# The second attention's side work moved between its four stretches, with the residual kept in DRAM

**Profiler page.** How to read it: one execution, slowest core, us unless ns; L and a number is a source line. 1 busy time by engine, 2 the same in 40 slices (tenths; PEclk the granted TensorE clock), 3 DMA queues, 4 the chain that set the end, 5 groups by cost and what they waited for, 6 DMA issues and landing times.

```text
span 4385.7 us, 59116 instructions
## 1 busy us (share of the span) xinstructions
PE 3312.0 (76%) x21180; PEld 1748.2 (40%) x21180; DVE 2759.3 (63%) x6518; ACT 1540.9 (35%) x3108; POOL 1747.1 (40%) x2542
## 2 busy tenths in 40 slices
PE   5558876788768877688776887678886788778876
PEld 3323443343434444344343443344343443434324
DVE  6844584856749566584656747486583856749437
ACT  2214333333324433233333333333333333324342
POOL 2621262633526244261533515354261633526216
PEclk8779898899979998799888999889997898979887
DMA  2022101121020210202102111112101121020210
GB/s 61 1 60 65 37 4 37 34 65 37 3 64 7 65 37 3 70 1 65 37 3 71 39 39 28 37 34 65 37 3 37 34 65 37 3 70 1 71 24 10
DMA packets 96908, 160.62 MB, mean 37 GB/s; under 512 B 13904, under 2 KB 33232, under 8 KB 95568
## 3 DMA queue, kind: packets, MB, share of 16 engines
q1 hardware_dynamic: 94704, 155.76, 14.1%
q10 hardware_dynamic: 1888, 0.84, 0.1%
HBM read 81.05 MB, written 58.72 MB: 32 GB/s over the span
## 4 chain that ended last, share of the span: by engine, by line
PE 33%; DVE 27%; POOL 15%; issue 11%; ACT 7%; DMA 5%; SPq 1%; POOLq 0%; ACTq 0%; DVEq 0%; another core or an unknown queue 0%
DVE NM L1474 8%; POOL HQ L756 4%; PE PS L1003 3%; PE PS L814 3%; DMA BIG<-content_parts_d 3%; PE PS L1076 3%; PE PS L1138 3%; PE PS L849 3%; PE PS L944 2%; PE PS L850 2%; POOL SC L750 2%; ACT XN L1226 2%; DVE ST L1380 2%; PE PS L1135 2%; PE PS L832 2%
## 5 line engine op out<-in xcount | busy, mean ns | idle before, releaser
L1214 ACT ACTIVATE BIG<-PS 128x512 f32<-128x512 f32 (+3 forms) x1536 | 701.7, 489 | 1006.6 <-PE PS L850 1002.5
L1474 DVE TENSOR_REDUCE NM<-PS 128x1 f32<-128x512 f32 (+3 forms) x1536 | 798.8, 546 | 126.4 <-PE PS L835 93.2
L832 PE MATMUL PS<-BIG 128*128 128x512 f16 (+3 forms) x1536 | 486.2, 351 | 314.6 <-DVE NM L1474 226.8
L849 PE MATMUL PS<-BIG 128*128 128x512 f16 (+3 forms) x1536 | 519.6, 346 | 121.6 <-ACT BIG L1214 51.3
L680 POOL TENSOR_SCALAR_AFFINE_SELECT BIG<-BIG 128x512 f32<-128x512 f32 x256 | 181.8, 710 | 905.3 <-ACT BIG L1214 904.9
L1003 PE MATMUL PS<-WGU_hi,SC 128*128 128x352 f16 x2048 | 489.0, 330 | 60.6 <-DVE SC L1581 43.5
L850 PE MATMUL PS<-QX,KX 128*128 128x512 f16 (+3 forms) x1536 | 515.7, 343 | 0.0
L706 POOL TENSOR_TENSOR SC<-SC 128x512 f32<-128x512 f32 x128 | 162.1, 1266 | 770.3 <-DVE SC L1642 770.3
L832 PEld LDWEIGHTS PS<-BIG 128*128 128x128 f16 x1536 | 150.1, 99 | 577.8 <-DVE NM L1474 427.8
L750 POOL TENSOR_TENSOR SC<-SC 128x352 f16<-128x352 f32 x256 | 238.6, 932 | 336.8 <-DVE SC L1418 326.5
L814 PE MATMUL PS<-BIG,VB 128*32 128x512 f32 (+3 forms) x3072 | 354.9, 537 | 20.9 <-POOL BIG L680 20.8
(11 more groups left out here) (213 smaller groups left out, 6009.0 us busy)
## 6 DMA issues: line engine op xcount, KB each, us to landing
BIG<-rope_parts_d SPq DMA_DIRECT2D x192, 256.0 KB, 4.0
rope_parts_d<-SC SPq DMA_DIRECT2D x128, 256.0 KB, 2.4
BIG<-content_parts_d SPq DMA_DIRECT2D x128, 128.0 KB, 5.6
XU<-n_L_attn_a_hidden_states SPq DMA_DIRECT2D x8, 1024.0 KB, 6.4
content_parts_d<-SC SPq DMA_DIRECT2D x64, 128.0 KB, 2.6
XV<-XU SPq DMA_DIRECT2D x8, 1024.0 KB, 5.6
out_y<-XV SPq DMA_DIRECT2D x8, 1024.0 KB, 4.5
content_parts_d<-CLQ SPq DMA_DIRECT2D x32, 128.0 KB, 2.6
```

Of the source, the lines that this page charges most:

```text
L832: last = mm(o[:, 0:w], q[:, s, qt * P:(qt + 1) * P], kk[:, s, k0:k1], start=True, stop=not diagonal)
L849: mm(o[:, 0:q1 - q0], kk[:, s, kt * P:(kt + 1) * P], q[:, s, q0:q1], start=True, stop=False)
L1214: ac.activation(PT[:, n % 2, s, 0:q1 - q0], ring(u, kind)[:, 0:q1 - q0], ACT.Exp, scale=SCALE_B).then_inc(e_done, 1)
L1474: ve.tensor_reduce(out, o[:, 0:k1 - k0], AX.X, ALU.max, negate=True).then_inc(m_done, 1)
```

**Old kernel.**

| | before |
|---|---|
| time, median of 3 | 4372.32 us (4372.05 to 4387.54) |
| profiled execution, its own time | 4387.45 us |
| its span | 4385.7 us |
| PE / DVE / POOL / ACT busy | 76% / 63% / 40% / 35% |
| mean granted TensorE clock | 0.878 of full |
| instructions | 59116 |

**Computes.**

```python
    x = L0_attn_a_hidden_states
    x = x + attn_a(layernorm(x))
    x = x + ffn(layernorm(x))
    x = x + attn_b(layernorm(x))
    x = x + ffn(layernorm(x))

def ffn(x):                                   # fp4_linear rounds both operands in blocks of 16
    gate = fp4_linear(x, w_gate)              # 256 -> 704
    y = fp4_linear(x, w_up)
    return fp4_linear(silu(gate) * y, w_down) # 704 -> 256

def attn_b(x):
    kv_c = rmsnorm(x @ W_kv) * g_kv           # 64 wide
    q_c = x @ W_q                             # 128 wide
    k = concat(heads(kv_c @ W_kdec), rope(heads(x @ W_krope)))
    q = concat(heads(q_c @ W_qdec), rope(heads(q_c @ W_qrope)))
    att = softmax(causal(q @ k.T * scale))
    return (att @ heads(kv_c @ W_vdec)) @ W_o
```

**Modification.** In the loop the side tasks stand as follows (tiles of the feed-forward in brackets):

| stretch | before | after |
|---|---|---|
| one | own maxima; out projection, project 2nd group, back feed-forward (8) | out projection, project 2nd group, first attention |
| two | project 3rd group, first attention | project 3rd group, front feed-forward (8) |
| three | project 4th group, front feed-forward (3) | project 4th group, latents, back feed-forward (4) |
| four | front feed-forward (5), latents, project first group | project first group, back feed-forward (4); maxima of the next batch's first group |

The residual rows of the next batch are written to DRAM in stretch four and read into XV in stretch one of the next turn, in place of a copy from XU to XV in stretch two. The output is stored two tiles at a time in stretches three and four, in place of one store in stretch two. A feed-forward that is cut in two takes moments, normalisation and the rounding of its input for its own tiles. In the last batch the back feed-forward of the batch before has 2, 4 and 2 tiles in stretches one to three.

```diff
-XU_FIRST, XV_FIRST = 3, 8
+FRONT_FF = {1: tuple(range(NT))}
+BACK_FF = {2: (0, 1, 2, 3), 3: (4, 5, 6, 7)}
+LAST_FF = {0: (0, 1), 1: (2, 3, 4, 5), 2: (6, 7)}
-def group_steps(g):
+def group_steps(maxima, ahead):
...
-    steps = [("M", i) for i in range(n_x if g == 0 else 0)] + [("N", 0)]
+    steps = [("M", i) for i in range(n_x if maxima else 0)] + [("N", 0)]
...
-        while g < 3 and x < n_x and x * (n_e - E_ALONE - E_LAST) < n_x * (i + 1 - E_ALONE):
+        while ahead and x < n_x and x * (n_e - E_ALONE - E_LAST) < n_x * (i + 1 - E_ALONE):
...
-T_STEPS, T_TIMES = zip(*(group_steps(g) for g in range(4)))
-def ff_times(tiles, first, alone):
-    ev, n = [], 2 * len(tiles)
-    at = {}
-    if first:
-        pair = [1.7, 2.7]
-        k0 = 4.2
-        ev += [(0.0, "moments", 0), (1.15, "norm", 0)]
-    else:
-        k0 = 0.8
-    t = k0
+GROUP_STEPS = {(m, x): group_steps(m, x) for m in (False, True) for x in (False, True)}
+def ff_times(tiles, base, alone):
+    ev, n, h0, p0 = [], 2 * len(tiles), 2 * base, base // 2
+    at, pair = {}, [1.7, 2.7]
+    ev += [(0.0, "moments", p0), (1.15, "norm", p0)]
+    t = 4.2
...
-        if first and k in (1, 5):
+        if k in (1, 5):
             pair.append(t)
-            t += 1.0
-    if first:
-        for p in range(4):
-            ev += [(pair[p], "pair", p), (pair[p] + 0.2, "pairscale", p), (pair[p] + 0.9, "pairpool", p),
-                   (pair[p] + 1.4, "xt", p), (pair[p] + 1.5, "xtcopy", p)]
+            t += 1.0 if len(pair) <= len(tiles) // 2 else 0.0
+    for p in range(len(tiles) // 2):
+        ev += [(pair[p], "pair", p0 + p), (pair[p] + 0.2, "pairscale", p0 + p), (pair[p] + 0.9, "pairpool", p0 + p),
+               (pair[p] + 1.4, "xt", p0 + p), (pair[p] + 1.5, "xtcopy", p0 + p)]
...
+        residual_d = nc.dram_tensor("residual_d", (NB, P, NT * C), F32, kind="Internal").ap()
...
-        OUT_B, LATENTS, ATT_A = ("out_b", (), 10.5), ("latents", (), 24.0), ("att_a", (), 54.0)
-        XU_PARTS, XV_PARTS = [(tuple(range(n)), tuple(range(n, NT))) for n in (XU_FIRST, XV_FIRST)]
+        def maxima_done(maxima, kind, i):
+            return i + 1 + (G * NCH if kind == "X" and maxima else 0)
+        OUT_B, LATENTS, ATT_A = ("out_b", (True,), 10.5), ("latents", (), 24.0), ("att_a", (), 54.0)
         def project_group(g, beside=True):
             return ("project", (g, beside), 14.5)
-        def feed_forward(xb, tiles, first, alone=False):
-            return ("ff", (xb, tiles, first, alone), ff_times(tiles, first, alone)[1])
+        def feed_forward(xb, tiles, base=0, alone=False, summed=False):
+            return ("ff", (xb, tiles, base, alone, summed), ff_times(tiles, base, alone)[1])
         def tasks(n, old, new):
-            if n == 0:
-                return ([OUT_B] if old else []) + [project_group(1)] + \
-                    ([feed_forward(XV, XV_PARTS[0], True)] if old else [])
-            if n == 1:
-                return ([feed_forward(XV, XV_PARTS[1], False)] if old and XV_PARTS[1] else []) + \
-                    [project_group(2)] + ([ATT_A] if new else [])
-            if n == 2:
-                return [project_group(3)] + ([feed_forward(XU, XU_PARTS[0], True)] if new else [])
-            return [feed_forward(XU, XU_PARTS[1], False), LATENTS, project_group(0)] if new else []
+            todo = [OUT_B] if n == 0 and old else []
+            if n < 3 or new:
+                todo.append(project_group((n + 1) % 4))
+            if new:
+                if n == 0:
+                    todo.append(ATT_A)
+                if n in FRONT_FF:
+                    todo.append(feed_forward(XU, FRONT_FF[n]))
+                if n == 2:
+                    todo.append(LATENTS)
+            if old:
+                back = BACK_FF if new else LAST_FF
+                if n in back:
+                    todo.append(feed_forward(XV, back[n], len(FRONT_FF.get(n, ())) if new else 0, False, n == 0))
+            return todo
...
-                stretch = T_TIMES[group][-1] / sum(STRETCH[task] * length for task, _, length in todo)
-                stretch = min(stretch * (LAST_STRETCH if group == 3 else 1.0), MOST_STRETCH)
+            if isinstance(group, tuple) and todo:
+                times = GROUP_STEPS[group[1:]][1]
+                stretch = min(times[-1] / sum(STRETCH[task] * length for task, _, length in todo), MOST_STRETCH)
...
-            run_phase(eng, 2, None, [feed_forward(XU, range(NT), True, True)], library)
+            run_phase(eng, 2, None, [feed_forward(XU, tuple(range(NT)), 0, True)], library)
             run_phase(eng, 3, None, [LATENTS, project_group(0, False)], library)
             for n in range(4):
-                run_phase(eng, 4 + n, n, tasks(n, False, True), library)
+                run_phase(eng, 4 + n, (n, n == 0, True), tasks(n, False, True), library)
             with eng.Fori(1, NB - 1):
                 for n in range(4):
-                    run_phase(eng, 8 + n, n, tasks(n, True, True), library)
+                    run_phase(eng, 8 + n, (n, False, True), tasks(n, True, True), library)
             for n in range(4):
-                run_phase(eng, 12 + n, n, tasks(n, True, False), library)
-            run_phase(eng, 16, None, [OUT_B, feed_forward(XV, range(NT), True, True)], library)
+                run_phase(eng, 12 + n, (n, False, n < 3), tasks(n, True, False), library)
+            run_phase(eng, 16, None, [("out_b", (False,), 10.5), feed_forward(XV, tuple(range(NT)), 0, True, True)], library)
...
-            def store_y(b):
-                sp.dma_start(y[bass.ds(b, 1), :, :].rearrange("a (t p) c -> p (a t) c", p=P), XV[:, :, :])\
-                  .then_inc(stored, 16)
-                sp.wait_ge(stored, 16)
+            def store_y(b, tiles):
+                t0, t1 = tiles[0], tiles[-1] + 1
+                sp.dma_start(y[bass.ds(b, 1), P * t0:P * t1, :].rearrange("a (t p) c -> p (a t) c", p=P),
+                             XV[:, t0:t1, :]).then_inc(stored, 16)
+            def store_back(b, tiles, base=0):
+                for j in range(0, len(tiles), 2):
+                    sp.wait_ge(d_added, base + j + 2)
+                    store_y(b, tiles[j:j + 2])
+                sp.wait_ge(stored, 16 * (len(tiles) // 2))
+            def park(b):
+                sp.dma_start(residual_d[bass.ds(b, 1), :, :].rearrange("a p n -> p (a n)"),
+                             XU[:, :, :].rearrange("p t c -> p (t c)")).then_inc(parked, 16)
+            def fetch(b):
+                sp.dma_start(XV[:, :, :].rearrange("p t c -> p (t c)"),
+                             residual_d[bass.ds(b, 1), :, :].rearrange("a p n -> p (a n)")).then_inc(fetched, 16)
...
             def group_phase(p, n, old, new, b):
                 extras()
-                if n == 1:
+                if n == 0:
                     if old:
-                        if XV_PARTS[1]:
-                            sp.wait_ge(d_added, len(XV_PARTS[1]))
-                        store_y(b - 1)
-                    sp.dma_start(XV[:, :, :], XU[:, :, :]).then_inc(moved, 16)
-                    sp.wait_ge(moved, 16)
+                        fetch(b - 1)
                     if new:
                         load_x(b + 1)
+                if n == 3 and new:
+                    park(b + 1)
                 if n < 3 or new:
                     stack((n + 1) % 4)
+                back = (BACK_FF if new else LAST_FF) if old else {}
+                if n in back:
+                    base = len(FRONT_FF.get(n, ())) if new else 0
+                    store_back(b - 1, back[n], base)
+                if n == 3 and not new:
+                    fetch(b)
+                    sp.wait_ge(fetched, 16)
+                if n == 3 and new:
+                    sp.wait_ge(parked, 16)
                 sp.wait_ge(extras_in, 16 * 5)
                 close(p)
...
+            park(0)
...
-            def normalise(xb):
-                act.wait_ge(moments_ready, 1)
-                for t in range(NT):
+            def normalise(xb, tiles, moments, number, done):
+                act.wait_ge(moments, number)
+                for t in tiles:
                     ac.activation(XN[:, t, :], xb[:, t, :], ACT.Identity, bias=S8[:, 3, t:t + 1],
-                                  scale=S8[:, 1, t:t + 1]).then_inc(xn_ready, 1)
+                                  scale=S8[:, 1, t:t + 1]).then_inc(done, 1)
...
-            def moments(xb, t0, dt, up=1.0):
-                for t in range(NT):
-                    yield t0 + dt * t / 12
+            def moments(xb, tiles, done, t0, dt, up=1.0):
+                some = slice(tiles[0], tiles[-1] + 1)
+                for n, t in enumerate(tiles):
+                    yield t0 + dt * n / 12
...
+                    if qt == 0 and after_fetch:
+                        dve.wait_ge(fetched, 16)
```

More of the change, by code:

```diff
@@ L325, in build @@
         xn_ready = psem("xn_ready")
+        l_moments = psem("l_moments")
+        lxn_ready = psem("lxn_ready")
```

(88 more changed lines are left out.)

60 lines of the change are left out of this document (30 added, 30 removed).

**Forecast.** In-order waits between PE, DVE and POOL were taken to bound each stretch, no engine being full. Rebalanced stretches would make a turn 515 us, 66 us less over six turns, first and last batch about even: 4300 us, range 4200 to 4390.

**Outcome.** New time over old: 1.0158, so slower.

| | before | after |
|---|---|---|
| time, median | 4374.76 us | 4446.91 us |
| ratio after / before | | 1.0158, 95% interval 1.0126 to 1.0191 |
| span of the profiled execution | 4385.7 us | 4454.6 us |
| PE / DVE / POOL / ACT busy | 76% / 63% / 40% / 35% | 76% / 61% / 39% / 35% |
| mean granted TensorE clock | 0.878 | 0.869 |

A forecast was written before the change was run, and what follows sets the result against it.

The forecast's parts named there:

- a turn of 515 us: Loop: the four new stretches last 124, 143, 134 and 114 us, 11 us less per turn, 66 us for six turns.
- the first and the last batch: Outside the loop: about even, with a few microseconds off for the stores by pairs at the end.
- the sum: Loop: the new stretches hold 101, 111, 105 and 88 us of TensorE work, priced by differences between old stretches.
- counted in the shares: Stretches one, three, four: fetch and closing stores cost some microseconds each, taken as included in the busy shares used.
- the 78% forecast: Stretch two: TensorE's busy share with eight feed-forward tiles, giving 143 us from 111 us of TensorE work.
- The strongest objection: Stretches two and three: feed-forward and latents chains stall attention, 10 us more each; turn 535 us, about 4425 us; slower 0.14.

**Why the prediction was wrong.**

The forecast was 4300 us, 1.7% faster, from a turn of 515 us; the kernel took 4446.91 us, 1.6% slower, with a turn of 535.4 us in place of 526.1. The six turns make 122 of the 147 us of the miss. By the profiled spans another 13 us lie in the first and the last batch, which were to come out about even.

**The main cause of the slowdown is the transfers that the change put on the borders between stretches.** Parking the residual in DRAM brings a fetch of 1 MB at the start of stretch one, for which VectorE stood 6.7 us and TensorE behind it 5.0 us; storing the output in pairs brings a store that the barrier at the end of stretches three and four waits for (2.2 us to land). With half of the fetch moved into stretch four, the kernel took 1.0078 of the time before (interval 1.0055 to 1.0101) in place of 1.0158; with the closing stores' waits taken off the barrier as well it took 1.0001 (0.9988 to 1.0015). So each of the two is worth about 0.8%, and together they are as much as the loss. The prediction saw both, called them some microseconds each, and then left them out of the sum as "counted in the shares", that is, in the share of each old stretch in which TensorE was busy. They were not: at no old border did an engine stand for a fetch or a store. The old border from stretch four to one had a wait of its own, for a stacking transfer of 5.58 us that the change did take away, but TensorE's idle time there still rose from 8.8 to 12.4 us.

**The other half of the missed turn is the sum itself: the feed-forward's tiles were priced too low.** The sum had TensorE busy for 405 us of a turn and idle for 110; it was busy for 415.5 and idle for 119.9 (means of six turns), against 406.8 and 119.3 before, with the same 2641 matmuls. The 405 us were added up from differences between old stretches: 65 us for the attention of a group with maxima and projection, 5.7 for a tile of feed-forward, 17 for the latents. The kernel after the change has a stretch of that attention alone, in its first batch, with TensorE busy for 60.4 us. Eight tiles beside it make 120.4 us, four tiles 89.9, the latents 69.7: 7.4 to 7.5 us a tile and 9.3 for the latents. These prices are differences too, and rough (for stretch three they give 99 us of TensorE, where 103 were measured), but stretch two shows the size of the error: it was forecast at 111 us of TensorE and 143 us in length, took 120.4 and 156.9; its busy share, 77%, was nearly the 78% forecast. The profile before the change held such a stretch too, in its last batch, with TensorE busy for 59.3 us; with it, the old stretch of three front tiles (82.6 us) gives 7.8 us a tile.

**Some gain in idle time was there, and did not reach the time.** With the half fetch and without the stores' waits, TensorE was idle for 113.0 us of a turn, 6 us less than before, and busy for 409.8, 3 us more; so the reordering is neutral in time, within 0.15%, though not in its parts. That profile is of the quickest execution of its kernel, 18 us under the median, so its turn of 522.8 us is no gain.

**A pause can cost more than its length.** The way from the last store to the next stretch became 1.6 us shorter at the end of stretches three and four; three gained 1.7 us, which is just that, but four gained 3.8 us. Part of the rest may be the clock. In a profile where stretch four came out in two lengths, 113.0 and 106.9 us, with equal work on VectorE, ScalarE and GpSimd and the same 3.9 us of idle TensorE at the border, the granted clock over its first 15 us was 0.57 in the long one and 0.82 in the short one, and TensorE's busy time for the same 585 matmuls was 89.9 and 84.5 us. So the clock can cost 6 us of a stretch, and a pause of one length was followed by either clock. Stretch one started at 0.50 after the change, and at 0.79 before with other matmuls. How much of the 1.6% is the clock and how much the waits stays open. The Trainium skill, "TensorE: Matmul & The Clock Gate", section "HAM oscillation — how this bites in real kernels", describes a kernel whose waits for DMA let the clock fall each time so that the next piece of work starts slow; the trace agrees in part, with 0.50 behind the fetch and 0.57 behind the store, against 0.77 and 0.89 in stretches two and three, which begin behind neither, but 0.82 also stood behind such a store.

**A task costs about the same wherever it goes.** The first group's maxima cost 17 us of stretch one and saved 17 us of stretch four when they were moved back. Eight back tiles in stretch four alone took three and four to 251.0 us, against 252.3 us when split, so a second start-up of the feed-forward costs next to nothing. Each of these is a single execution, read by its stretches. What did shorten stretch two was less work: with 17.6 us of VectorE's time taken out of its maxima, it fell by 13.8 us. From 60 to 135 us of this stretch VectorE is busy for 13.4 to 14.6 of every 15 us, so maxima placed there find little idle time. Letting them begin earlier left stretch two at 155.5 us, but only 4 of the 48 fell into its first 45 us, where VectorE is half idle; whether that front could be filled is not shown.

**The strongest objection had the right turn.** It gave 535 us per turn and 4425 us, from chains of the feed-forward and the latents that hold TensorE's order back in stretches two and three, by 10 us each. Those two stretches came out 14 and 5 us over the forecast, and with the transfers off the borders they still took 155.5 and 137.7 us, 12.5 and 3.7 over. That the chains are the reason is not shown: in stretch two TensorE's work was priced 9 us too low, and VectorE's time for the maxima moved its end.

**What to carry to other kernels.**

When work is moved between stages that end in a barrier, list first what each border gains and what it loses: a transfer that is waited for there stops TensorE (for 5 us behind the fetch here), and the clock behind it can be the low one, however small the DMA share of the span (0.15 of a turn here). The Trainium skill, "DMA: Bandwidth & Descriptors", section "Rules for kernel authors", advises to issue early and wait late; here that advice, applied to one fetch and two stores, was worth 1.6% of the kernel. Price a task from a stretch that holds little else: the attention alone had 59.3 us of TensorE in the old profile, and the differences of mixed stretches gave 65. Check such a price by moving the task (here 17 us for the maxima, at both places).

**What the runs showed of the hardware.**

The granted clock at the start of a stretch took different values from turn to turn in one execution of one program (0.57 and 0.82 over 15 us), behind the same 3.9 us of idle TensorE, and this went with 6 us of 113. So stretches of one profile should be compared over several turns before a difference of this size is read as an effect.

Narrowing a reduction on VectorE from widths of 128 to 512 columns to 32 took it from a mean of 547 to 180 ns: a third of its time is left with a small part of its columns.
